# Graph attention with residual and layer norm: cross-partition sums moved to GpSimd, Wq rounded by VectorE, epsilon fed into the variance

### Which function is being tuned?

```python
def _L0_gnn_ref(query, key, value, adj_matrix, Wq, bq, Wk, bk, Wv, bv, Wm, bm):
    q = query @ Wq.T + bq
    k = key @ Wk.T + bk
    v = value @ Wv.T + bv
    scale = q.shape[0] ** 0.5
    scores = jnp.einsum('nd,md->nm', q, k) / scale
    adj_scores = scores * adj_matrix
    adj_scores = jnp.where(jnp.abs(adj_scores) < 1e-05, -1000000000.0, adj_scores)
    prob = jax.nn.softmax(adj_scores, axis=-1)
    x = jnp.einsum('nm,md->nd', prob, v)
    return x @ Wm.T + bm
x = _layernorm(x + _L0_gnn_ref(x, key, value, adj, Wq, bq, Wk, bk, Wv, bv, Wm, bm), axis=-1)
```

### What was edited?

The three sums over the partitions go from TensorE to GpSimd's `partition_all_reduce`; the row sums come back to one column per group by a product with the identity and a reduction on VectorE. VectorE rounds every slice of Wq, ScalarE only x. The first slice of Wq is loaded through SyncE's queue instead of ScalarE's. The warm-up of TensorE is 9 matmuls on a constant tile instead of 10 on a tile that VectorE sets. The rounding of Wk and q is interleaved. At the end, epsilon enters the variance as one more tuple of the statistics, and GpSimd takes the power -0.5 in place of ScalarE's square root and VectorE's Newton step; the last group of rows is scaled and stored in two halves, through two queues.

```diff
--- before.py
+++ after.py
...
-WARM_UP = 10
-R_AT = (2, 2)
...
-OUT_PARTS = [(0, WHOLE, 7), (1, WHOLE, 1), (3, HALVES[0], 6), (2, WHOLE, 5), (3, HALVES[1], 0)]
-STAT_SLOTS = (0, 1, 3, 2, 4)
+OUT_PARTS = [(0, WHOLE, 7), (1, WHOLE, 1), (2, WHOLE, 6), (3, HALVES[0], 5), (3, HALVES[1], 0)]
+STATS, EPS_TUPLE = 6, 3
+STAT_WIDTH = 2 * STATS + EPS_TUPLE
+EPS_AT = (STATS, STATS, STATS, 2 * STATS)
...
             sp.dma_start(xt_s[:, 0], xw[0][:, 0:ROWS]).then_inc(xt0_in, 16)
+            sp.dma_start(wq_s[:, 0], xw[0][:, ROWS:]).then_inc(wq0_in, 16)
...
-            for g in range(G):
-
-                sp.wait_ge(*((scaled, 1) if g == G - 1 else (normed, g + 1)))
+            for g in range(G - 1):
+                sp.wait_ge(normed, g + 1)
                 sp.dma_start(out_t[:, g], y[:, g]).then_inc(out_stored, 16)
+            sp.wait_ge(scaled, 1)
+            sp.dma_start(out_t[:, G - 1, HALVES[0]], y[:, G - 1, HALVES[0]]).then_inc(out_stored, 16)
             sp.wait_ge(out_stored, 16 * G)
+            sp.wait_ge(last_stored, 16)
...
-            pe.wait_ge(ones_done, 1)
+            ones = nc.const_aps.tensor(1.0, [P, P], F32)
             for _ in range(WARM_UP):
-                pe.matmul(bank[:, 0, 0:P], ones[:], ones[:], start=True, stop=True)
+                pe.matmul(bank[:, 0, 0:P], ones, ones, start=True, stop=True)
...
-                        pe.wait_ge(*((wq0_hi, 1) if c == 0 else (wq_hi, c)))
+                        pe.wait_ge(wq_hi, c + 1)
...
-                    if (o, d) == R_AT:
-
-                        pe.wait_ge(ones_done, 2)
-                        pe.wait_ge(q_bk_lo, 1)
-                        pe.matmul(bank[:, 7], ones_r[:], q_bk_h[:], start=True, stop=False, skip_group_check=True)
-                        pe.matmul(bank[:, 7], ones_r[:], q_bk_l[:], start=False, stop=True,
-                                  skip_group_check=True).then_inc(r_mm, 1)
...
-                if kt == ROW_SPREAD_TILE:
-
-                    pe.wait_ge(vb_hi, 1)
-                    pe.wait_ge(ones_done, 2)
-                    pe.wait_ge(wvm_lo, 2)
-                    pe.matmul(bank[:, BIAS_BANK], ones_r[:], vb_h[:], start=True, stop=False, skip_group_check=True)
-                    pe.wait_ge(vb_lo, 1)
-                    pe.matmul(bank[:, BIAS_BANK], ones_r[:], vb_l[:], start=False, stop=True,
-                              skip_group_check=True).then_inc(vb_spread, 1)
...
-            pe.wait_ge(summed, len(VALUE_UNITS) - 1)
-            for g in range(G):
-                mm = pe.matmul(bank[:, SUM_BANK, g:g + 1], sums[:, 0, cols(g)], ones[:, 0:1], start=True, stop=True,
-                               skip_group_check=True)
-            mm.then_inc(row_sums, 1)
 
 
 
             for k, (g, out_cols, to) in enumerate(OUT_PARTS):
-                if to == SUM_BANK:
-                    pe.wait_ge(rinv_done, 1)
-                if to == BIAS_BANK:
-                    pe.wait_ge(xb_done, G)
...
-            act.dma_start(wq_s[:, 0], xw[0][:, ROWS:]).then_inc(wq0_in, 16)
             act.wait_ge(xt0_in, 16)
             act.activation(xt_h[:, 0], xt_s[:, 0], ACT.Copy).then_inc(xt_hi, 1)
             for c in range(1, C):
                 act.wait_ge(xw_in[c - 1], 16)
                 act.activation(xt_h[:, c], xt_s[:, c], ACT.Copy).then_inc(xt_hi, 1)
-                act.activation(wq_h[:, c], wq_s[:, c], ACT.Copy).then_inc(wq_hi, 1)
...
+            round_wk(0)
+            round_wk(1)
+            act.wait_ge(bias_in, 16)
+            round_q(0)
+            round_wk(2)
+            round_q(1)
+            round_wk(3)
+            round_q(2)
+            round_q(3)
...
-            act.wait_ge(q_bk_done, C)
-            act.activation(q_bk_h[:], q_bk[:, C - 1], ACT.Copy).then_inc(q_bk_hi, 1)
-            act.wait_ge(r_mm, 1)
-            act.activation(r_rows[:], bank[:, 7], ACT.Copy).then_inc(r_done, 1)
...
-            act.wait_ge(ones_done, 3)
-            act.activation(dev[:, G:G + 1], eps[:], ACT.Sqrt).then_inc(dev_done, 1)
...
-            def root(g):
-                act.wait_ge(var_ready, g + 1)
-                act.activation(dev[:, g:g + 1], mean_var[:, g, 1:2], ACT.Sqrt, bias=eps[:]).then_inc(dev_done, 1)
-
-            root(0)
             for g in range(G - 1):
-                if g == G - 2:
-                    root(G - 1)
                 act.wait_ge(shift_ready, g + 1)
                 act.activation(y[:, g], y[:, g], ACT.Identity, bias=shift[:, g:g + 1],
                                scale=rs[:, g:g + 1]).then_inc(normed, 1)
-                if g + 1 < G - 1:
-                    root(g + 1)
+            act.wait_ge(scaled, 2)
+            act.dma_start(out_t[:, G - 1, HALVES[1]], y[:, G - 1, HALVES[1]]).then_inc(last_stored, 16)
+            act.wait_ge(last_stored, 16)
+
+        @block.gpsimd
+        def _(pool):
+            pool.wait_ge(wq_lo, C - 1)
+            pool.memset(minus_half[:], -0.5).then_inc(half_set, 1)
+            pool.wait_ge(q_bk_done, C)
+            pool.partition_all_reduce(r_rows[:], q_bk[:, C - 1], P, ADD_PARTITIONS).then_inc(r_done, 1)
+            pool.wait_ge(vb_part, C + 1)
+            pool.partition_all_reduce(vb_rows[:], vb[:], P, ADD_PARTITIONS).then_inc(vb_spread, 1)
+            pool.wait_ge(summed, len(VALUE_UNITS) - 1)
+            pool.partition_all_reduce(row_sum, sums[:, 0], P, ADD_PARTITIONS).then_inc(row_sums, 1)
+            pool.wait_ge(half_set, 1)
+            for g in range(G):
+                one = slice(g, g + 1)
+                pool.wait_ge(var_ready, g + 1)
+                pool.tensor_tensor(rs[:, one], mean_var[:, g, 1:2], minus_half[:, one], ALU.pow).then_inc(root_done, 1)
+                if g < G - 1:
+                    pool.wait_ge(root_done, g + 1)
+                    pool.tensor_scalar(shift[:, one], mean_var[:, g, 0:1], rs[:, one], -1.0, ALU.mult,
+                                       ALU.mult).then_inc(shift_ready, 1)
...
-            dve.memset(ones[:], 1.0).then_inc(ones_done, 1)
-            dve.memset(ones_r[:].bitcast(F32), 1.0).then_inc(ones_done, 1)
-            dve.memset(eps[:], EPS).then_inc(ones_done, 1)
-            dve.wait_ge(wq0_in, 16)
-            dve.tensor_copy(wq_h[:, 0], wq_s[:, 0]).then_inc(wq0_hi, 1)
             for c in range(C):
+                dve.wait_ge(*((wq0_in, 16) if c == 0 else (xw_in[c - 1], 16)))
+                dve.tensor_copy(wq_h[:, c], wq_s[:, c]).then_inc(wq_hi, 1)
...
+            dve.memset(stats[:], 0.0).then_inc(eps_set, 1)
+            dve.wait_ge(eps_set, 1)
+            for g in range(G):
+                dve.memset(stats[:, g, EPS_AT[g] + EPS_TUPLE - 1:EPS_AT[g] + EPS_TUPLE], EPS * D).then_inc(eps_set, 1)
             dve.wait_ge(summed, len(VALUE_UNITS) - 2)
             dve.tensor_tensor(sums[:, 0], sums[:, 0], sums[:, 1], ALU.add).then_inc(summed, 1)
+            dve.wait_ge(row_sums, 1)
+            row_sum_g = row_sum.rearrange("p (g k) -> p g k", k=P)
+            dve.tensor_tensor(row_sum_g, row_sum_g, ident[:].unsqueeze(1).broadcast_to([P, G, P]),
+                              ALU.mult).then_inc(own_sums, 1)
+            dve.wait_ge(own_sums, 1)
+            dve.tensor_reduce(rinv[:], row_sum_g, AX.X, ALU.add).then_inc(own_sums, 1)
+            dve.wait_ge(own_sums, 2)
+            dve.reciprocal(rinv[:], rinv[:]).then_inc(rinv_done, 1)
...
+                first = (k - g) * STATS
                 dve.wait_ge(y_done, k + 1)
-                dve.bn_stats(stats[:, STAT_SLOTS[k]], y[:, g, c]).then_inc(stats_done, 1)
+                dve.bn_stats(stats[:, g, first:first + STATS], y[:, g, c]).then_inc(stats_done, 1)
...
-            def first_guess(g):
-                dve.wait_ge(dev_done, g + 2)
-                dve.reciprocal(guess[:, g:g + 1], dev[:, g:g + 1]).then_inc(root_op[g], 1)
-
-            def newton_product(g):
-                one = slice(g, g + 1)
-                dve.wait_ge(root_op[g], 2)
-                dve.scalar_tensor_tensor(nt[:, one], guess[:, one], minus_half[:, one], guess[:, one], ALU.mult,
-                                         ALU.mult).then_inc(root_op[g], 1)
-
-            def newton_step(g):
-                one = slice(g, g + 1)
-                dve.wait_ge(root_op[g], 3)
-                dve.scalar_tensor_tensor(rs[:, one], nt[:, one], 1.5, guess[:, one], ALU.add,
-                                         ALU.mult).then_inc(root_op[g], 1)
-
-            def shifts(g):
-
-                dve.wait_ge(root_op[g], 4)
-                dve.scalar_tensor_tensor(shift[:, g:g + 1], mean_var[:, g, 0:1], -1.0, rs[:, g:g + 1], ALU.mult,
-                                         ALU.mult).then_inc(shift_ready, 1)
...
+                dve.bn_aggr(mean_var[:, g], stats[:, g, 0:EPS_AT[g] + EPS_TUPLE]).then_inc(var_ready, 1)
...
+            for g in range(G - 1):
                 residual(g)
                 statistics(g)
                 moments(g, g + 1)
-                halve(g)
-                first_guess(g)
-                newton_product(g)
```

(145 more changed lines are left out.)

### What does the profiler show before the change?

One profiled execution on the slowest core, in us unless ns is written; L12 is line 12 of the kernel. 1 busy time (PEld: TensorE's weight loads), 2 busy tenths in 40 slices (PEclk: granted clock), 3 DMA queues, 4 the chain that ended last, 5 costly groups with the idle time before them and its releaser, 6 DMA issues.

```text
span 237.1 us, 2583 instructions; the slowest of 8 cores (233.7 to 237.1 us)
## 1 busy us (share of the span) xinstructions
PE 228.4 (96%) x1012; PEld 189.7 (80%) x1012; DVE 191.3 (81%) x223; ACT 123.3 (52%) x143; POOL 0.2 (0%) x4
## 2 busy tenths in 40 slices
PE   7799999999999999999999999999999999999990
PEld 7588888888888888888888888888888888888880
DVE  0775886979179999988898999987999999752584
ACT  2656686853145775663332955554555565343132
POOL 0000000000000000000000000000000000000000
PEclk9999999999999999999999999999999999999998
DMA  6999955000999885582401842404040000000022
GB/s 135 304 349 294 336 189 177 0 3 4 319 304 323 310 324 192 176 273 86 175 0 4 295 147 88 174 2 180 3 176 0 0 3 0 0 1 0 3 85 92
DMA packets 10286, 32.75 MB, mean 138 GB/s; under 512 B 801, under 2 KB 929, under 8 KB 8226
## 3 DMA queue, kind: packets, MB, share of 16 engines
q1 hardware_dynamic: 10130, 32.32, 40.4%
q10 hardware_dynamic: 144, 0.26, 0.3%
HBM read 31.53 MB, written 1.05 MB: 137 GB/s over the span
## 4 chain that ended last, share of the span: by engine, by line
PE 94%; DMA 3%; DVE 2%; ACT 0%; issue 0%
PE bank L258 29%; PE bank L260 29%; PE bank L259 29%; DMA xw_s<-xw_in 3%; PE bank L276 2%; PE bank L280 1%; PE bank L284 1%; DVE y L717 1%; DVE stats L723 0%; PE bank L382 0%; ACT xt_h L427 0%; DVE y L790 0%; PE bank L344 0%; PE bank L338 0%; DVE nt L743 0%
## 5 line engine op out<-in xcount | busy, mean ns | idle before, releaser
L260 PE MATMUL bank<-p_h,lo 128*128 128x512 f32 x128 | 49.9, 390 | 0.0
L258 PE MATMUL bank<-p_h,hi 128*128 128x512 f32 x128 | 49.9, 389 | 0.0
L258 PE MATMUL bank<-qp_h,hi 128*128 128x512 f32 x128 | 49.8, 389 | 0.0
L260 PE MATMUL bank<-qp_h,lo 128*128 128x512 f32 x128 | 49.8, 389 | 0.0
L259 PE MATMUL bank<-p_l,hi 128*128 128x512 f32 x128 | 49.8, 389 | 0.0
L259 PE MATMUL bank<-qp_l,hi 128*128 128x512 f32 x128 | 49.8, 389 | 0.0
L527 DVE TENSOR_TENSOR lo<-raw,hi 128x1024 fp32r<-128x1024 f32 x34 | 41.2, 1217 | 0.1
L409 ACT ACTIVATE hi<-raw 128x1024 fp32r<-128x1024 f32 x34 | 35.2, 1045 | 5.2 <-DMA raw<-keyT_in 5.2
L463 ACT ACTIVATE mag<-t_s 128x1024 f32<-128x1024 f32 (+1 forms) x17 | 17.2, 1012 | 34.1 <-DVE t_s L585 34.1
L479 ACT ACTIVATE p_h<-t_s 128x1024 fp32r<-128x1024 f32 (+1 forms) x17 | 17.2, 1010 | 32.8 <-PE bank L260 32.8
L585 DVE TENSOR_TENSOR t_s<-bank,adj_s 128x1024 f32<-128x1024 f32 (+1 forms) x17 | 19.7, 1158 | 10.8 <-DMA adj_s<-adj_in 6.6
(11 more groups left out here) (107 smaller groups left out, 241.0 us busy)
## 6 DMA issues: line engine op xcount, KB each, us to landing
raw<-keyT_in SPq DMA_DIRECT2D x8, 1024.0 KB, 11.4
adj_s<-adj_in SPq DMA_DIRECT2D x8, 1024.0 KB, 8.7
raw<-value_in SPq DMA_DIRECT2D x8, 1024.0 KB, 5.4
xw_s<-xw_in SPq DMA_DIRECT2D x3, 512.0 KB, 8.1
wk_s<-Wk_in SPq DMA_DIRECT2D x4, 256.0 KB, 9.7
raw<-WmT_in SPq DMA_DIRECT2D x1, 1024.0 KB, 18.1
raw<-Wv_in SPq DMA_DIRECT2D x1, 1024.0 KB, 7.3
y<-x_in SPq DMA_DIRECT2D x1, 1024.0 KB, 6.5
```

The lines of the kernel that those rows point to most:

```text
L258: pe.matmul(dst, ah, bh, start=start, stop=False, skip_group_check=True)
L260: return pe.matmul(dst, al, bh, start=False, stop=stop, skip_group_check=True)
```

### How fast was the old version?

| | before |
|---|---|
| time, median of 3 runs | 237.4 us (236.94 to 238.87) |
| the profiled execution | 238.88 us |
| its span, slowest of 8 cores | 237.1 us (others from 233.7) |
| PE busy | 228.4 us (96%) |
| DVE busy | 191.3 us (81%) |
| ACT busy | 123.3 us (52%) |
| POOL busy | 0.2 us (0%) |
| chain that ended last | PE 94%, DMA 3%, DVE 2% |

### What happened to the run time?

Change in run time: +7.8%.

| | before | after |
|---|---|---|
| median | 237.44 us (236.94 to 238.87, 4 executions) | 255.78 us (254.13 to 256.32) |
| profiled execution | 238.88 us | 254.13 us |
| its span, slowest core | 237.1 us | 251.9 us |
| ratio after / before | | 1.078, 95% interval 1.070 to 1.086 |

The change was forecast at 235.2 us and measured 255.8. In each of the six executions timed then, one or two pairs of neighbouring cores were given a lower TensorE clock than the rest for most of the span, and they set the time.

A forecast was written before the change was run, and what follows sets the result against it. TensorE, 96% busy with 94% of the chain of waits, was taken as the bound. 237.4 - 1.7 (matmuls removed) - 0.4 (end) = 235.3, taken as 235.2 us, range 232.6 to 238.6.

The forecast's parts named there:

- The matmuls taken off TensorE: On TensorE: two k-bias matmuls, two for the output's bias row and eight for row sums go, saving 1.7 us.
- Each sum over the partitions has somewhat under 4 us before TensorE waits: GpSimd's first sum (from q_bk ready) and last (before o_l) each have somewhat under 4 us before TensorE waits.
- The sum of the row sums: GpSimd's last sum, starting at 212.7 us; VectorE, after about 1.5 us more work, should reach o_l by 217.95.
- The end: Last residual to scaling, 2.2 us: one power on GpSimd and an earlier-leaving first half should save some 0.4 us.
- The start stays as it is within half a us: Kernel start: the load decides the first matmul; slow first-slice matmuls (0.43 us) give VectorE time for the Wq slices.
- The rival that the forecast named for a slower kernel: A partition sum takes 6 us, both tight ones stall TensorE over 2 us each: 239.9 us; slower by over 1%: 0.17.

### Why was the prediction wrong?

**The main cause.** The kernel was forecast at 235.2 us and measured 255.8, because in each of the six executions timed at first one or two pairs of neighbouring cores had a mean TensorE clock of 0.88. In the profiled one the pair of cores 2 and 3 ran at 0.81 of the full clock of 2.4 GHz from about 11 to 170 us and at 1.00 before and behind. In that stretch each of the two issued 614 matmuls where a core at full clock issued 702. The difference is 88 x 0.225 us = 19.8 us, and the spans were 251.9 us against 231.8. The metric is the slowest core, so the six other cores, all faster than most of before, did not count. The sum of the forecast started from the time before, measured at full clock, and put nothing for the clock; that is the step that failed, and the range (232.6 to 238.6) held no such case.

The Trainium skill, "TensorE: Matmul & The Clock Gate", section "Seeing it yourself", tells of a peak-current limiter that takes a whole die to 13/16 of the clock once three of its cores run dense matmuls, and holds it while the load lasts. The level agrees with this trace (0.81). The rest agrees only in part. Cores 0 and 1, on the die of the limited pair 2 and 3, kept 1.00, and the pair had 1.00 back from 172 us on, under the same load. Of all 57 executions on record, of both kernels and their variants, in which a pair had a mean clock below 0.95 (called limited here, the others undisturbed), twelve had all four cores of a die limited; in the other 45 at least one pair of each die kept the full clock. In six a pair's mean clock was only 0.81 to 0.85, as if the limit lasted to the end or nearly so, and these took 264 to 273 us. And with eight dense cores, 42 of 67 executions of the kernel before were not limited at all.

**Is it the change's doing?** Not shown, once the two kernels ran side by side. On one chip the changed kernel had a limited pair in 3 of 11 executions and the kernel before in 6 of 21; on another it was 7 of 8 and 13 of 17. The first measurement, 6 of 6 against 0 of 4, stands without an explanation: either that chip set the two kernels apart, or it was a run of bad luck. The ratio of 1.078 is therefore the price of the limiter, not of the instructions that were changed. Of those, the sums on GpSimd are ruled out as what starts it: the clock fell at 11 us, the first sum starts at 22.9 at the earliest, and the kernel before, which has no such sum, was limited in 25 of 67 executions, and with only the new start (the first Wq slice loaded behind that of x, the warm-up on the constant tile, VectorE rounding all of Wq) in 3 of 4. A hint remains that the load of the first Wq slice behind that of x plays a part (moved alone in the kernel before: 6 of 11, against 6 of 25 beside it; moved back in the changed kernel: 2 of 11), but with counts as small as these that can be chance, and from chip to chip the share differs by more.

**What did set the chance** was TensorE's start. With 24 warm-up matmuls instead of 10, so that it went from the warm-up into the first stage without a pause, the kernel before was limited in 1 of 12 executions against 13 of 17 beside it on the same chip. The changed kernel with 24 instead of 9 was limited in none of 11 against 3 of 11, which alone could be chance. Whether it is the missing pause, the later start or the steadier step of all cores stays open: with a late start after a pause of over 3 us none of 5 was limited, which is too few to tell. What sets the limiter off, and what ends it at about 170 us, can't be seen in these traces.

**What the forecast said of the undisturbed kernel** came out in direction, at about 0.6 of the size. Beside the kernel before on one chip, the executions of the changed kernel without a limited pair stood at a ratio of 0.9944 (95% interval 0.9927 to 0.9961), some 1.3 us of 237.2, where 2.2 was forecast. By TensorE's start times, in us, on two undisturbed cores (core 5 of before, core 5 of after; wq_l is the remainder part of Wq):

| from, to | before | after | difference |
|---|---|---|---|
| start to the last wq_l group of the first stages | 16.21 | 15.52 | -0.69 |
| to the first score matmul | 15.03 | 16.28 | +1.25 |
| to the first output matmul | 187.22 | 186.06 | -1.16 |
| to the last matmul | 11.07 | 10.91 | -0.16 |
| to the end | 6.07 | 5.23 | -0.84 |

- The matmuls taken off TensorE were put at 1.7 us, 0.46 of them before the scores. The two stages from the scores to the last matmul lost 1.32 us, as they should.
- "Each sum over the partitions has somewhat under 4 us before TensorE waits" failed for the first. q_bk, the row that is summed for the k bias, was ready at 22.77 us on core 0 and the sum ended at 27.02, 4.25 us later; the seed of a bank with it (1.03 us) and both parts of the first slice of qp, the product q·Wk, still follow, 2.44 us together. TensorE ran out of q·Wk matmuls at 27.75, so 27.75 - 22.77 - 2.44 = 2.5 us were left for the sum. It stood for 1.56 us; from start to start that costs 1.7, as matmuls in a row overlap a little. Less the 0.46 us for two matmuls taken off, that is the +1.25.
- The sum of the row sums took 3.23 us and was hidden, as forecast: VectorE was ready for o_l at 214.1 and it began at 214.28.
- The end was put at -0.4 and gained 0.84. From the start of the last aggregate of mean and variance to the scaling the root went from 1.19 to 0.89 us, and the whole way from the last matmul to the scaling is 0.34 shorter; the other 0.50 lie behind the scaling, where the last store is now two halves over two queues.
- "The start stays as it is within half a us" undersold it. It was 0.69 us earlier on these two cores, and the cores are more even: with the load of the first Wq slice back on ScalarE's queue the changed kernel's cores ended between 230.4 and 235.2 us instead of 231.8 to 234.0, and its undisturbed executions were no faster than those of the kernel before (0.9994 [0.9961, 1.0026]). In the changed kernel the order of that load is thus worth most of the 1.3 us, since the slowest core sets the time; moved alone in the kernel before it gave no gain clear of noise (0.9983 [0.9956, 1.001]).

Why the room was smaller than forecast shows in when q_bk was ready and when q·Wk ended. Kernel before, core 2, on which the bound was read, VectorE and then TensorE:

```profile
23.79 2.32 DVE L565 SCALAR_TENSOR_TENSOR q_bk<-bank,bk_scaled,q_bk 128x512 f32<-128x512 f32 x3
...
32.53 0.39 PE L260 MATMUL bank<-q_h,wk_l 128*128 128x512 f32 x1
```

and kernel after, core 0:

```profile
16.43 0.68 DVE L512 TENSOR_TENSOR wk_l<-wk_s,wk_h 128x512 fp32r<-128x512 f32 x1
...
17.69 0.68 DVE L512 TENSOR_TENSOR wk_l<-wk_s,wk_h 128x512 fp32r<-128x512 f32 x1
...
20.45 2.32 DVE L558 SCALAR_TENSOR_TENSOR q_bk<-bank,bk_scaled,q_bk 128x512 f32<-128x512 f32 x3
...
27.52 0.39 PE L256 MATMUL bank<-q_h,wk_l 128*128 128x512 f32 x1
```

Before, q_bk was ready at 26.11 us and q·Wk ended 6.65 us later (6.65 to 8.0 on the eight cores), after only 4.98 (on the six undisturbed cores 4.9 to 5.0). Two parts of the change account for the 1.67 us. The two matmuls taken off stood in this stretch (0.46). And the interleaved rounding puts two subtractions for Wk between those for q on VectorE, so q_bk is ready 7.01 us after the first q_l began, where it was 5.80 (1.21). The forecast read its bound in the old order of instructions. This is read from the two traces; no run put the interleaving back alone. On four of the eight cores of the kernel before, TensorE itself had stood 0.2 to 1.2 us for the remainder of q_bk, so there the change costs less than 1.25.

The rival that the forecast named for a slower kernel, a sum of 6 us with stalls of over 2 us at two places and 239.9 us, did not come: one stall of 1.56 us was all.

### What carries over to other kernels?

On an all-core kernel at 96% TensorE, look at the granted clock of every core before any row of the trace: here one pair at 0.81 cost 20 us, fifteen times what the edit moved. Where executions at a lower clock can occur, give them a place in the range, and compare the kernels side by side on the same chip until undisturbed executions of both are there. A budget for hiding work is worked out for the order of instructions that the change makes, not the old one, and counts all that hangs behind the new step, not only the step.

### What did the runs show of the hardware?

- The limiter acted on pairs of neighbouring cores, at times on both pairs of a die. In the two limited traces it set in between 10 and 13 us and ended under full load about 160 us later. It struck the same kernel in 12 of 46 executions on one chip and in 13 of 17 on another. At 0.81 of the clock a core issued 558 matmuls in 145 us where one at full clock issued 637, 0.88 of them.
- It answered to the first microseconds: warm-up matmuls on a tile of ones up to about 8 us brought the executions with a limited pair from 29 of 57 (both kernels, beside it on the same chips) to 1 of 23. They cost the changed kernel 0.9 us (236.67 against 235.75, the median of its undisturbed executions), where a limited pair mostly costs 18 to 20, and in six of 57 limited executions 27 to 35. The one limited execution of the 23 was of this costly kind (272.8 us).
- `partition_all_reduce` of 128x512 float32 took 3.23 us when VectorE was idle at its start, and 4.11 us where VectorE had just begun to subtract two SBUF operands. Core 0 of the kernel after, VectorE's timeline in three cuts, first the instruction ahead of the sum:

```profile
22.69 1.22 DVE L512 TENSOR_TENSOR lo<-raw,hi 128x1024 fp32r<-128x1024 f32 x1
```

then the next one, which has the same shape, and the third:

```profile
23.82 3.27 DVE L512 TENSOR_TENSOR lo<-raw,hi 128x1024 fp32r<-128x1024 f32 x1
```

```profile
27.01 1.21 DVE L512 TENSOR_TENSOR lo<-raw,hi 128x1024 fp32r<-128x1024 f32 x1
```

The sum was issued at 22.91, while the first ran until 23.91, and ended at 27.02, 3.1 us after that; the second took 3.27 us instead of 1.22 and ended with the sum. The Trainium skill, "SBUF — State Buffer", section "SBUF: two separate sides", says that VectorE with two SBUF inputs and a GpSimd instruction that reads SBUF hold a shared port pair exclusively, and the later one blocks until the first has finished. GpSimd's wait agrees: 0.9 us of the 4.11 are the wait for VectorE. VectorE's wait agrees in part: the second subtraction was held up by 2.05 us, but after a full block it would have ended 1.2 us behind the sum, and by the profile, which is rough for such a GpSimd instruction, it ended with it. No run isolated this, but the second of the three sums of the kernel after has both orders. Core 0, VectorE first and then GpSimd:

```profile
141.75 1.21 DVE L512 TENSOR_TENSOR p_l<-t_s,p_h 128x1024 fp32r<-128x1024 f32 x1
141.92 4.13 POOL L496 PARTITION_ALL_REDUCE vb_rows<-vb  x1 [114.91 <-DVE vb L686]
```

and core 2, where the sum came first:

```profile
158.67 3.23 POOL L496 PARTITION_ALL_REDUCE vb_rows<-vb  x1 [130.78 <-DVE vb L686]
159.05 2.94 DVE L512 TENSOR_TENSOR p_l<-t_s,p_h 128x1024 fp32r<-128x1024 f32 x1 [0.48 <-ACT p_h L455]
```

The same sum takes 4.13 us behind the subtraction and 3.23 ahead of it, and the same subtraction 1.21 us ahead of the sum and 2.94 behind it.
